# A graph layer whose adjacency product takes the normalised rows, with W and bias applied to the aggregate

**Trace summary.** The page is one execution under the profiler, slowest core; times in us unless marked ns, Lnnn a source line. Parts: engine busy times, 40 slices in busy tenths (PEclk is TensorE's granted clock), DMA queues, the critical chain, the costliest instruction groups (busy, mean ns, idle before and its releaser), DMA issues.

```text
span 468.8 us, 8059 instructions
## 1 busy us (share of the span) xinstructions
PE 409.6 (87%) x2112; PEld 283.1 (60%) x2112; DVE 239.3 (51%) x1081; ACT 143.6 (31%) x379; POOL 191.3 (41%) x198
## 2 busy tenths in 40 slices
PE   3799999999999999999999657999998988879620
PEld 2455444444444544445587535999997878869610
DVE  6572136436365362663676873465564454439521
ACT  3222220131201312012122221466564545526400
POOL 1000000004716024060244412577777777777771
PEclk9899999999999999999999955899999999989955
DMA  7999999999989889788822993799999999935333
GB/s 216 411 380 425 424 371 421 384 383 358 347 322 310 287 298 336 292 303 289 291 103 58 379 352 92 229 333 366 365 363 337 307 305 289 271 103 154 106 91 112
DMA packets 69646, 135.54 MB, mean 289 GB/s; under 512 B 8555, under 2 KB 41863, under 8 KB 60400
## 3 DMA queue, kind: packets, MB, share of 16 engines
q1 hardware_dynamic: 46576, 118.18, 70.7%
q10 hardware_dynamic: 16896, 8.52, 6.9%
q0 software_dynamic: 6144, 8.50, 5.1%
HBM read 116.06 MB, written 23.27 MB: 297 GB/s over the span
## 4 chain that ended last, share of the span: by engine, by line
PE 67%; DMA 12%; DVE 7%; issue 6%; POOL 5%; SPq 2%; POOLq 0%; ACT 0%; DVEq 0%
PE acc L716 35%; DMA pair_out<-h_sb,y_to 8%; PE bank L848 7%; PE bank L858 7%; PE acc L736 6%; POOL pair_out L338 4%; PE acc L813 3%; PE bank L841 2%; PE bank L759 2%; DMA adj_sb<-adj_t 2%; DMA adj_sb<-pair_out 1%; SPq L228 1%; PE bank L729 1%; PE bank L753 1%; PE bank L747 1%
## 5 line engine op out<-in xcount | busy, mean ns | idle before, releaser
L716 PE MATMUL acc<-adj_sb,h_sb 128*128 128x512 f32 x384 | 169.7, 594 | 0.0
L329 POOL DMA_INDIRECT dispatched_rows<-rows_sb,slot_of x64 | 63.7, 995 | 218.5 <-DMA dispatched_rows<-zeros 107.4
L338 POOL DMA_INDIRECT pair_out<-h_sb,y_to x128 | 125.3, 979 | 49.3 <-issue 26.3
L716 PEld LDWEIGHTS acc<-adj_sb,h_sb 128*128 128x128 f32 x384 | 71.1, 190 | 80.4 <-issue 80.4
L684 DVE TENSOR_SCALAR h_sb<-bank,xb 128x128 f32<-128x128 f32 x128 | 44.8, 350 | 43.8 <-PE bank L858 42.0
L415 ACT ACTIVATE hid_t<-bank,adj_sb 128x128 f32<-128x128 f32 x120 | 37.5, 363 | 30.0 <-PE bank L848 28.1
L848 PE MATMUL bank<-xb_t,adj_sb 128*128 128x128 f32 x240 | 37.1, 277 | 1.7 <-DVE xb_t L657 1.4
L657 DVE COPY xb_t<-bank 128x128 f32<-128x128 f32 x128 | 36.2, 283 | 4.7 <-PE bank L841 4.3
L841 PE MATMUL bank<-cst,xb 128*128 128x128 f32 x128 | 35.6, 280 | 1.8 <-DMA xb<-dispatched_rows 1.8
L858 PE MATMUL bank<-adj_sb,hid_t 128*128 128x128 f32 x240 | 37.0, 277 | 0.0
L736 PE MATMUL acc<-adj_sb,h_sb 128*128 128x512 f32 x64 | 33.3, 618 | 2.7 <-DMA adj_sb<-adj_t 2.7
(11 more groups left out here) (125 smaller groups left out, 487.0 us busy)
## 6 DMA issues: line engine op xcount, KB each, us to landing
adj_sb<-adj_t SPq DMA_DIRECT2D x56, 1024.0 KB, 8.0
adj_sb<-w_experts SPq DMA_DIRECT2D x60, 257.0 KB, 4.5
wb<-w_experts SPq DMA_DIRECT2D x40, 257.0 KB, 4.5
dispatched_rows<-zeros SPq DMA_DIRECT2D x8, 1040.0 KB, 11.1
xb<-dispatched_rows ACTq DMA_DIRECT2D x32, 260.0 KB
adj_sb<-adj_tail SPq DMA_DIRECT2D x8, 1024.0 KB, 5.5
zeros<-w_experts SPq DMA_DIRECT2D x16, 257.0 KB, 4.4
adj_sb<-pair_out SPq DMA_DIRECT2D x16, 256.0 KB, 3.4
```

Of the source, the lines that this page charges most:

```text
L329: pool.indirect_dma_start(out=rows_dram[:, :], out_offset=bass.IndirectOffsetOnAxis(ap=slot_of[:, k, t:t + 1], axis=0), in_=rows_sb[:, k, ...
L338: pool.indirect_dma_start(out=pair_out[:, :], out_offset=bass.IndirectOffsetOnAxis(ap=y_to[:, m:m + 1], axis=0), in_=y_sb[:, m, :], in_off ...
L716: last = pe.matmul(bank_acc[:, :], h_sb[:, c, :], adj_sb[:, s, i, :], start=(c == 0), stop=(c == TILES - 1))
```

**Old kernel.**

- median of 3 runs: 469.39 us (468.1 to 470.39)
- span of the profiled execution: 468.8 us
- TensorE busy: 409.6 us (87%)
- VectorE busy: 239.3 us (51%)
- ScalarE busy: 143.6 us (31%)
- GpSimd busy: 191.3 us (41%)
- TensorE's part of the chain that ended last: 67%
- DMA's part of it: 12%
- moved by DMA: 135.54 MB, mean 289 GB/s

**Reference program.**

```python
h = jnp.einsum('nd,ed->ne', _layernorm(x), W) + b
x = x + jnp.matmul(adj, h)
xf = _layernorm(x)
logits = xf @ Wr + br
topk_logits, topk_idx = jax.lax.top_k(logits, 2)
gates = jax.nn.softmax(topk_logits, axis=1)
for e in range(64):
    h = jax.nn.relu(xf @ W1[e] + b1[e])          # 128 -> 256
    y = h @ W2[e] + b2[e]                        # 256 -> 128
    out = out + combine[:, e:e + 1] * y          # combine: the two gates of each row
x = x + out
```

**Change tried.** The adjacency product takes the normalised rows themselves, with column 127 set to one by GpSimd, as its weights. W transposed and the bias are applied to the aggregate in `back`, whose transposition becomes a product with `wt`: this holds the rows 0 to 126 of W transposed, each less row 127, and the bias as its last row (the columns of a normalised row sum to zero, so column 127 is minus the sum of the others). The transposition, the product with W, the copy and the bias addition per tile go away. The eight groups of x and the eight slots of adj for chunk 0 are loaded in turn, and the constants and W after them.

```diff
@@ loads (SyncE), GpSimd, ScalarE, VectorE @@
-                if g == 0:
-                    sp.dma_start(cst[:, :], consts).then_inc(consts_in, 16)
-                if g == 1:
-                    sp.dma_start(wt[:, :], w_t).then_inc(gnn_w_in, 16)
-                    sp.dma_start(b_bc[:, :], b.rearrange("(o d) -> o d", o=1).to_broadcast([P, D])).then_inc(gnn_w_in, 16)
-
-            for s in range(SLOTS):
-                sp.dma_start(adj_sb[:, s, :, :], adj_t[0, :, s * CPS:(s + 1) * CPS, :]).then_inc(adj_in[s], 16)
+                sp.dma_start(adj_sb[:, g, :, :], adj_t[0, :, g * CPS:(g + 1) * CPS, :]).then_inc(adj_in[g], 16)
+            sp.dma_start(cst[:, :], consts).then_inc(consts_in, 16)
+
+            sp.dma_start(wt[:, :], w_b).then_inc(gnn_w_in, 16)
+            sp.dma_start(w_last[:, :], w_row.rearrange("(o d) -> o d", o=1).to_broadcast([P, D])).then_inc(gnn_w_in, 16)
...
+            pool.memset(h_sb[:, :, D - 1:D], 1.0).then_inc(ones_set, 1)
             pool.memset(b2_sb[:, :, :], 0.0).then_inc(b2_zeroed, 1)
...
-            for g in range(N_AHEAD):
+            for g in range(TILES // GROUP):
                 root(g)
-            for c in range(TILES):
-                act.wait_ge(xnt_done, c + 1)
-                if c >= 2:
-                    act.wait_ge(h_done, c - 1)
-                act.copy(xn_t[:, c % 2, :], bank[c % 2][:, 0:P]).then_inc(xnt_copied, 1)
-                if c % GROUP == GROUP - 1 and c // GROUP + N_AHEAD < TILES // GROUP:
-                    root(c // GROUP + N_AHEAD)
...
-                    dve.tensor_scalar(h_sb[:, c, :], x_sb[:, c, :], h_mv[:, c, 0:1], h_rstd[:, c:c + 1],
+                    dve.tensor_scalar(h_sb[:, c, 0:D - 1], x_sb[:, c, 0:D - 1], h_mv[:, c, 0:1], h_rstd[:, c:c + 1],
                                       ALU.subtract, ALU.mult).then_inc(xn_ready, 1)
...
-            def finish_h(g):
-                if g == 0:
-                    dve.wait_ge(gnn_w_in, 32)
-                dve.wait_ge(h_done, (g + 1) * GROUP)
-                dve.tensor_tensor(h_sb[:, g * GROUP:(g + 1) * GROUP, :], h_ps[g % 2][:, :].rearrange("p (q d) -> p q d", d=D),
-                                  b_bc[:, :].rearrange("p (o d) -> p o d", o=1).to_broadcast([P, GROUP, D]),
-                                  ALU.add).then_inc(h_ready, 1)
-
-            for g in range(TILES // GROUP + N_AHEAD):
-                if g < TILES // GROUP:
-                    normalise(g)
-                if g == N_AHEAD - 1:
-                    from_consts()
-                if g >= N_AHEAD:
-                    finish_h(g - N_AHEAD)
+            def fold_w():
+
+                dve.wait_ge(gnn_w_in, 32)
+                dve.tensor_tensor(wt[0:D - 1, :], wt[0:D - 1, :], w_last[0:D - 1, :], ALU.subtract).then_inc(w_folded, 1)
+
+            for g in range(TILES // GROUP):
+                normalise(g)
+            from_consts()
+            fold_w()
@@ TensorE @@
-            pe.wait_ge(consts_in, 16)
-            for c in range(TILES + G_LAG):
-                if c == 0:
-                    pe.wait_ge(gnn_w_in, 32)
-                if 2 <= c < TILES + 2:
-                    t = c - 2
-                    pe.wait_ge(xnt_copied, t + 1)
-                    if t % GROUP == 0 and t >= 2 * GROUP:
-                        pe.wait_ge(h_ready, t // GROUP - 1)
-                    pe.matmul(h_ps[t // GROUP % 2][:, t % GROUP * D:(t % GROUP + 1) * D], xn_t[:, t % 2, :], wt[:, :],
-                              start=True, stop=True).then_inc(h_done, 1)
-                if c >= G_LAG:
-                    t = c - G_LAG
-                    pe.wait_ge(h_ready, t // GROUP + 1)
-                    if t % CPS == 0:
-                        pe.wait_ge(adj_in[t // CPS], 16)
-                    last = pe.matmul(acc[0][:, :], h_sb[:, t, :], adj_sb[:, t // CPS, t % CPS, :], start=(t == 0), stop=(t == TILES - 1))
-                    if t % CPS == CPS - 1:
-                        last.then_inc(adj_used, 1)
-                if c < TILES:
-                    pe.wait_ge(xn_ready, c + 1)
-                    pe.transpose(bank[c % 2][:, 0:P], h_sb[:, c, :], ident).then_inc(xnt_done, 1)
+            pe.wait_ge(ones_set, 1)
+            for t in range(TILES):
+                pe.wait_ge(xn_ready, t + 1)
+                if t % CPS == 0:
+                    pe.wait_ge(adj_in[t // CPS], 16)
+                last = pe.matmul(acc[0][:, :], h_sb[:, t, :], adj_sb[:, t // CPS, t % CPS, :], start=(t == 0), stop=(t == TILES - 1))
+                if t % CPS == CPS - 1:
+                    last.then_inc(adj_used, 1)
...
             def back(j, tiles):
                 pe.wait_ge(agg_copied, j + 1)
                 for q in range(tiles):
-                    last = pe.transpose(agg_ps[:, q * P:(q + 1) * P], agg_t[:, q * P:(q + 1) * P], ident)
+                    last = pe.matmul(agg_ps[:, q * D:(q + 1) * D], agg_t[:, q * P:(q + 1) * P], wt[:, :], start=True, stop=True)
                 last.then_inc(agg_back, 1)
...
             pe.wait_ge(router_w_in, 4 * 16)
+            pe.wait_ge(w_folded, 1)
             pe.wait_ge(small_ready, 2)
```

More of the change, by code:

```diff
@@ L35 @@
 GROUP = 4
-N_AHEAD = 2
-G_LAG = 2 * GROUP
 BLOCKS = (N * K + E * (P - 1)) // P + 1
@@ L67, with gnn_moe @@
 assert BLOCKS == 128 and BLOCKS % TURN == 0 and TURNS == LATE
-def gnn_moe(nc, x, adj_t, adj_tail, w_t, b, w_router, b_router, w_experts, b2, consts, out):
+def gnn_moe(nc, x, adj_t, adj_tail, w_b, w_row, w_router, b_router, w_experts, b2, consts, out):
     F32, BF16 = mybir.dt.float32, mybir.dt.bfloat16
@@ L98, in gnn_moe @@
         wt = sb("wt", [P, D])
-        b_bc = sb("b_bc", [P, D])
+        w_last = sb("w_last", [P, D])
         wr = sb("wr", [P, E])
@@ L107, in gnn_moe @@
         adj_sb = sb("adj_sb", [P, SLOTS, CPS, CHUNK])
-        xn_t = sb("xn_t", [P, 2, P])
         h_stats = sb("h_stats", [P, TILES, 6])
@@ L190, in gnn_moe @@
         agg_ps, xlnt_ps, logit_ps, rank_ps, expert_ps = bank[0:5]
-        h_ps = bank[4:6]
         combt_ps, bias_banks = acc[0], (acc[1], bank[5])
@@ L200, in gnn_moe @@
         h_step, h_var, h_sqrt, xn_ready = sem("h_step"), sem("h_var"), sem("h_sqrt"), sem("xn_ready")
-        xnt_done, xnt_copied, h_done, h_ready = sem("xnt_done"), sem("xnt_copied"), sem("h_done"), sem("h_ready")
+        ones_set, w_folded = sem("ones_set"), sem("w_folded")
         agg_copied, agg_back = sem("agg_copied"), sem("agg_back")
@@ L908 @@
     adj_tail = adj[WHOLE * CHUNK:].reshape(2, TAIL * P, TILES, P).transpose(0, 3, 2, 1)
+    w_t = np.asarray(L0_gnn_W).T
     w1 = np.asarray(L0_ffn_W1)
@@ L919 @@
     ins = {
-        "x": x, "adj_t": adj_t, "adj_tail": adj_tail, "w_t": np.asarray(L0_gnn_W).T, "b": L0_gnn_b, "w_router": L0_ffn_Wr,
+        "x": x, "adj_t": adj_t, "adj_tail": adj_tail, "w_b": np.concatenate([w_t[:D - 1], np.asarray(L0_gnn_b)[None]]), "w_row": w_t[D - 1], "w_router": L0_ffn_Wr,
         "b_router": L0_ffn_br, "w_experts": np.concatenate([w1, w2, b1], axis=2), "b2": L0_ffn_b2, "consts": consts,
```

**Outcome.** Run time went down by 2.6%.

| | before | after |
|---|---|---|
| median | 469.89 us (4 runs, 468.1 to 472.16) | 457.47 us (4 runs, 456.59 to 458.98) |
| span of the profiled execution | 468.8 us | 454.5 us |
| ratio | | 0.9739, 95% interval 0.9717 to 0.976 |

The account below looks back on a forecast made before the run. The prediction took the opening to be bound by TensorE once its first adjacency slot has landed. Its sum was 469.4 - 16.5 + 3.4 = 456.3, say 456.5 us, range 452.5 to 461.

Parts of the forecast that it names:

- first product at 7.5 us: Opening of chunk 0: TensorE's first adjacency product starts at 7.5 us, with the first slot behind one group of x.
- 2.8 us for the group and 2.5 for the slot: Opening loads: a group of x lands about 2.8 us after issue; one megabyte at 426 GB/s takes 2.5 us more.
- 27.7 us of products and 2 for the cold clock: Chunk 0 on TensorE: 32 tiles at 0.865 us make 27.7 us, and slow cold first products cost 2 us.
- 3.4 us for a slot with its group of x: Chunk 0 loads: slot plus x group moves in about 3.4 us, against TensorE's 3.46 per slot and VectorE's 3.1 per group.
- The rate of 280 GB/s for x: Chunk 0 loads: x, moved in small pieces, transfers at some 280 GB/s.
- Later transfers have room.: After chunk 0: the steady stretch needs about 385 GB/s including zeros, while 401 was moved from 62 to 90 us.
- the close forecast for the start of chunk 1: End of chunk 0: chunk 1 begins at 37.2 us, 16.5 us saved.
- 3.4 us for a real product on the way back: Way back from the aggregate on TensorE: 0.43 us more for seven full aggregates, half for two tail ones, 3.4 us.
- -16.5 + 3.4: Whole kernel: 16.5 us saved by the start of chunk 1, 3.4 us given back on the way back.

**Why the prediction was right.**

The main cause: in the opening TensorE gets its first adj product at 6.8 us instead of 16.1, and then spends 0.86 us on a tile instead of 1.19 (on 24 of the 32; the last eight cost little more than 0.86 before as well), so that chunk 1 begins at 36.8 us instead of 53.8. It takes both parts of the change. With the algebra alone the kernel took 465.05 us, with the load order alone 472.1 us, with both 457.47, and with neither 469.67 to 469.89:

| | x first, then adj | x and adj in turn |
|---|---|---|
| W on the tiles, in the loop of chunk 0 | 469.67 us | 472.1 us |
| W on the aggregate | 465.05 us | 457.47 us |

- **The start, "first product at 7.5 us".** It came at 6.78. A group of x and one megabyte of adj are all that the first product needs, issued at 0.73 and 1.23 us. The terms that the forecast gave, 2.8 us for the group and 2.5 for the slot, lead from 0.73 to 6.0; the remaining 1.5 us to its 7.5 were given no reason, and 0.7 of them weren't needed. The early start is there only because the product takes normalised rows: with W still on the tiles, the same load order put the first product at 18.3 us, since the first finished tiles then waited for VectorE, which first had to normalise a group of x that now lands at 14.7 us.
- **Chunk 0, "27.7 us of products and 2 for the cold clock".** 29.27 us: 32 products of 0.865 us are 27.7, and the slow beginning cost 1.6 (2.2 with the load order of before, 2.6 with a transposition on the way back). The bound was TensorE's own time. With one 128-column product added to each tile, two of the three records that the change had removed, a tile cost 1.08 us and chunk 1 began 6.5 us later (462.86 us in all). One transposition and one product with W per tile were together 0.33 us, 1.19 less 0.86.
- **The transfers, "3.4 us for a slot with its group of x".** The slots were issued 3.36 us apart from the fifth on (at 7.33, 10.71, 14.06 and 17.41 us), 390 GB/s for 1.31 MB, against TensorE's 3.46 us a slot. The rate of 280 GB/s for x had no row behind it; with the slot at the 424 GB/s of 40 to 50 us, 0.9 us are left for the group, about 290. TensorE didn't wait for one inside chunk 0.
- **"Later transfers have room."** This was the weak step. It looked at the rates of the steady stretch and not at the moment when chunk 1 begins: its first slot was issued at 25.70 us behind the last slots of chunk 0 and the small loads, and landed at 36.74, when TensorE had waited 0.73 us. By this trace a still shorter chunk 0 would have saved nothing, since its last step was that transfer; no run tested it. With the cheaper way back TensorE came to chunk 1 at 36.9 us and didn't wait there, but 0.39 us for the third slot. Later the room was there: the changed kernel has no wait from 36.78 us until the tail, and moved 423 GB/s from 62 to 90 us. There is luck in the close forecast for the start of chunk 1 (37.2 us, measured 36.78): the start came 0.7 us earlier and the slow beginning cost 0.4 less than said, and the unforeseen wait took 0.7 back.
- **The price, "3.4 us for a real product on the way back".** With the transposition put back alone (W and bias left out) the kernel took 454.08 us, 3.4 less. In the trace chunks 1 to 6 grow by 3.00 us: 2.7 for the way back (0.89 us instead of 0.44 per chunk), and 0.27 because the first products after the 0.73 us wait took 3.70 us instead of 3.43. The tail grows by 0.56. The Trainium skill, "FP8 and Floating Point Precision", section "TensorE Precision Notes", gives a true float32 product four passes through the array. Four times 128 columns at 2.4 GHz would be 0.21 us, an estimate by that page. The trace agrees: 0.89 us for four products of 128 columns is 0.22 each.
- **The sum.** Foretold 13.1 us, -16.5 + 3.4. The traces have 17.0 saved when chunk 1 begins and 3.6 given back from there to the experts, so 13.4, and the timed runs 12.3 (11.3 to 13.3). The 1 us between is not assigned to anything: the expert stage, which nothing here touches, differs by as much between executions (178.3 to 179.4 us).

What stays open: whether a still earlier arrival of chunk 1's first slot, by moving the small loads, gives back the 0.73 us. It wasn't tried.

**What to carry to other kernels.**

A product with a small matrix that is applied to every tile before a large product can be applied to the result instead where the large product is linear in it. Here 24 conversions of 0.33 us in a stage bound by TensorE were exchanged for 0.45 us more per chunk of the result. With the old load order the other eight ran while TensorE waited for its first slot; that they are gone is what lets the new order start the products early. Count both sides, since the second is paid in every chunk. The order of loads is worth what the consumer's whole dependency chain lets through: price it together with the work between the load and its use, as the same order cost 2.3 us with one algebra and saved 7.6 with the other.

**What the runs showed of the hardware.**

In every profile here the first products ran slowly after TensorE had been idle. The weight loads of the kernel after (timeline, PEld) are 0.86 us apart at first and 0.43 from 10.1 us on:

```profile
8.62 0.34 PEld L706 LDWEIGHTS acc<-adj_sb,h_sb 128*128 128x128 f32 x1 [0.52 <-issue]
9.47 0.34 PEld L706 LDWEIGHTS acc<-adj_sb,h_sb 128*128 128x128 f32 x1 [0.52 <-issue]
10.14 0.19 PEld L706 LDWEIGHTS acc<-adj_sb,h_sb 128*128 128x128 f32 x1 [0.34 <-issue]
10.57 0.19 PEld L706 LDWEIGHTS acc<-adj_sb,h_sb 128*128 128x128 f32 x1 [0.24 <-DVE h_sb L450]
```

TensorE had done nothing before its first product at 6.78 us. Twice the spacing fits the lower of the clock's two levels, 1.2 GHz, and then 2.4; the windows above nevertheless read a granted clock of 1.00 for the whole stretch, and so does the kernel after with the load order of before, whose first products at 15.31 us were as slow. In the kernel before, where TensorE had worked from 7.9 us and then waited 2.7 us for the slot, the reading does show it: 0.59 from 16.10 to 20.30 us, where the first product took 1.87 us. So at TensorE's first work in these kernels the spacing of the records, and not the reading, tells of the slow stretch.

The other thing not foreseen: the issue of a slot on SyncE took 0.5 us for the first three, 2.45 for the fourth and 2.8 to 3.2 from the fifth on, so that the engine that issues was held at the pace of the transfers. In chunk 0 it did no harm, as the slots still came in time. But the loads of chunk 1 were issued from 25.70 us only, when the first slots had long been free; whether an earlier issue would have spared the wait of 0.73 us isn't shown, since the transfers were already moving 386 GB/s from 20 to 30 us.
